# Gated cross-attention with a mixture of experts on eight cores: maxima, rows and weighted values in another order

## The chip, the cores and the metric

The kernel runs on one Trainium2 chip, on all 8 cores. Each core works on four of the 32 batches by itself; the cores exchange nothing. The metric is the device time in microseconds of the slowest core.

## The reference, cut to what matters

```python
x = x + tanh(g_xattn) * xattn(layernorm(x), ctx, ctx)        # x: 32 x 56 x 128, ctx: 32 x 1500 x 96
x = x + tanh(g_ffn)   * moe(layernorm(x))

def xattn(query, key, value):                                # 16 heads of 8 columns
    q, k, v = heads(query @ Wq + bq), heads(key @ Wk + bk), heads(value @ Wv + bv)
    attn = softmax(q @ k.T * 8 ** -0.5)                      # 56 queries x 1500 keys in each head
    return concat(attn @ v) @ Wo + bo

def moe(x):                                                  # 8 experts, the best 2 of each token
    gates = softmax(x @ Wg + bg), kept for the top 2 and normalised
    h = gelu(x @ W1[e] + b1[e])                              # 128 -> 512
    return sum_e gates[e] * (h @ W2[e] + b2[e])
```

## The kernel before, in words

The order of everything is written out by hand. Four engines run one list of jobs, each its own part of it, and semaphores tie them together. An engine works strictly in the order of its program: what stands behind a waiting instruction waits too.

**Units.** One batch has 16 heads and 56 queries, so 896 rows of scores, in two halves of 448 (`n` = 0, 1), over 12 tiles of 125 keys. A unit is one half and one tile: 24 units (steps 0 to 23) in each batch, 96 in all. `score_unit` (L1073) is two matmuls into one of three banks of `scores_ps`. ScalarE turns a unit into probabilities with one exponential (L704), in a ring of `SLOTS` buffers. `value_unit` (L1096) weighs the values of one unit with 4 matmuls (8 passes) that use 17 of the 128 columns each, into `pv_ps`. The value units are done in blocks: `weighed_after` (L389) lets `GROUP` = 6 of them follow the score unit of every sixth step, the last 6 follow the loop.

**Maxima.** The softmax subtracts a maximum of each row, and it is found ahead of time for the next batch: 21 maxima jobs in each batch (`max_job`), each one matmul of 500 columns on TensorE (L1037, three banks of `prep_ps`) and one reduction on VectorE (L755). The first 12 (0 to 11) belong to the first half, the other 9 (12 to 20) to the second. Behind the 12th and behind the 21st VectorE makes the negated maxima (`neg_max`, L763) and spreads them on a diagonal (`max_diag`, L768). A row job then turns the diagonal into a row, with one TensorE matmul (L1046) into `misc_ps`, and the row is copied into `q_quad` by ScalarE (L640), for batch 0 by VectorE (L778). `MAX_STEPS` gives the steps at which the maxima stand, `ROW_LAG` how many steps behind its last maximum a row job stands, and it is put first among the jobs of its step. I write max 1.11 for the maximum 11 of batch 1, row 1.0 for its first row job.

**Key and value jobs.** `key_job` projects the keys of a third of a batch (three matmuls, L1016 to L1019, for batches 2 and 3), `value_job` its values (8 passes, L1056). ScalarE reads both (L632, L654). `KEY_STEPS` and `VALUE_STEPS` place them.

**One bank for all of these.** Key, value and row jobs of the loop, and the jobs of the first token tile in batches 2 and 3 ("acc", "heads", "project", "tokens", "logits", "gates", "biases"), all write the one bank `misc_ps`. In order of the list, each waits until the job before it in that bank has been read:

```python
        for job in order:
            ...
                bank = FRONT_BANKS.get(job, "misc")
                bank_wait[job] = bank_read[bank]
                bank_read[bank] = read_of(job)
```

For a row job "read" is `rows_placed`, for a key `k_full_ready`, for a value `val_copied`, for "heads" `headsT_copied`.

**Front.** Ahead of the loop a list `FRONT` mixes the first 15 maxima of batch 0 with keys and values of batches 0 and 1, in banks named by `FRONT_BANKS`. VectorE needs row 0.0 placed before score unit 0 can start.

**Behind the loop.** The second token tile is finished on `misc_ps` (transposed, normalised, projected, second layer norm, gates), while TensorE multiplies the experts: `hidden` (L1159, 8 matmuls for an expert), `second` (L1179, 8 matmuls), `keep_hidden` (L895) and `add_expert` (L884) on VectorE, gelu on ScalarE.

In a step the score unit comes first, then a block of values if there is one, then the jobs. The steps of batches 0 and 2 of the old and the new order, as the lists give them (the maxima stand under the batch whose units run meanwhile):

```
           before                                     after
0.0-0.5    max 0.15 .. 0.20, value 1.1 at 0.2         max 0.15 .. 0.20, value 1.2 at 0.5
0.6        block, max 1.0, value 1.2                  max 1.0
0.7        row 0.1, max 1.1                           max 1.1
0.8        max 1.2                                    block, row 0.1, max 1.2
0.9-0.11   key 2.0, max 1.3, max 1.4                  key 2.0, max 1.3, max 1.4
0.12-0.13  block, max 1.5, max 1.6                    max 1.5 and 1.6, max 1.7
0.14-0.16  key 2.1, max 1.7, max 1.8                  key 2.1, max 1.8, block and max 1.9
0.17-0.19  max 1.9, block and max 1.10, max 1.11      max 1.10 and 1.11, nothing, max 1.12
0.20-0.21  key 2.2, row 1.0 and max 1.12              row 1.0 and key 2.2, max 1.13
2.3-2.5    max 2.18 and acc, max 2.19, 2.20 and heads max 2.19 and acc, max 2.20, nothing
2.6-2.7    block, max 3.0, row 2.1, 3.1 and project   max 3.0 and heads, row 2.1 and max 3.1
2.8-2.10   max 3.2, value 3.0, max 3.3                block, 3.2, value 3.0, 3.3 and project
2.13-2.14  max 3.6 and tokens, value 3.1              max 3.7, value 3.1
2.16-2.20  3.8, 3.9, block, 3.10, 3.11, value 3.2     block, 3.9 and tokens, 3.10 and 3.11, nothing,
                                                      3.12, row 3.0 and value 3.2
```

## Time and profile before

| | us |
|---|---|
| median of three runs | 142.79 (142.77 to 144.78) |
| the profiled execution | 142.4 |
| span of its cores, first to last instruction | 139.3 to 140.2 |
| from the first score unit (starts at 23.45) to the last block of values (starts at 111.32) | 87.9 |

The core read here is core 6, with a span of 140.2 us; some 2.2 us of the 142.4 lie around the span. TensorE's granted clock is 1.00 on all cores. In the timelines a matmul's start can be trusted and its end is modelled, so I measure TensorE from start to start.

### The profile page before, as it was taken

The page shows a single profiled execution, that of the slowest core. Times are in us where ns is not written, and L with a number is a line of the kernel's source. Part 1 is how long each engine was busy: PE and PEld are TensorE (multiplying, and loading weights), DVE is VectorE, ACT ScalarE, POOL GpSimd, SP SyncE. Part 2 cuts the span into 40 slices and gives each one's busy share as a digit, 9 for nine tenths or more (in the row PEclk, how much of TensorE's full clock was granted, in tenths as well). Part 3 has the DMA queues.
Part 4 walks back from the last instruction along what each step waited for, and adds up shares of the span by engine and source line. Part 5 has one row for each costly group of instructions (what it writes and reads, how often), then busy time and mean ns, then how long its engine had stood idle before and what let it go on. Part 6 is the DMA issues. An engine that isn't in the chain of part 4 may idle for free.

```text
span 140.1 us, 3737 instructions; the slowest of 8 cores (139.3 to 140.2 us)
## 1 busy us (share of the span) xinstructions
PE 127.2 (91%) x1478; PEld 107.7 (77%) x1478; DVE 90.5 (65%) x197; ACT 82.9 (59%) x172; POOL 56.2 (40%) x74
## 2 busy tenths in 40 slices
PE   6889987989998999997987979897999979999993
PEld 3237846978877987886875868786998969999992
DVE  5626998859866767357797647778843454577442
ACT  3176453859867779777764646875646792336400
POOL 5239979877948824963950200004000002400000
PEclk9999999999999999999999999999999999999999
DMA  4883579999950799300499989990000000000000
GB/s 104 173 248 93 130 133 247 231 230 231 218 150 7 163 194 226 80 5 0 84 204 226 203 213 304 299 319 22 0 5 0 5 0 0 5 2 16 0 0 16
DMA packets 5343, 16.75 MB, mean 120 GB/s; under 512 B 1231, under 2 KB 2476, under 8 KB 5326
## 3 DMA queue, kind: packets, MB, share of 16 engines
q1 hardware_dynamic: 5038, 16.25, 48.6%
q10 hardware_dynamic: 288, 0.27, 0.7%
q8 instruction: 11, 0.18, 0.6%
q14 instruction: 6, 0.05, 0.1%
HBM read 7.15 MB, written 0.11 MB: 52 GB/s over the span
## 4 chain that ended last, share of the span: by engine, by line
PE 72%; DVE 16%; issue 3%; DMA 3%; ACT 3%; SPq 1%; ACTq 0%
PE pv_ps L1105 14%; PE prep_ps L1037 12%; PE scores_ps L1092 11%; PE prep_ps L1191 10%; DVE part_max L755 9%; PE misc_ps L1056 5%; PE prep_ps L1175 5%; PE scores_ps L1175 5%; DMA ctx_gelu<-ctxT_dram 3%; DVE max_diag L768 3%; PE misc_ps L1046 2%; PE scores_ps L1010 1%; PE pv_ps L1010 1%; ACT key_full L632 1%; DVE neg_max L763 1%
## 5 line engine op out<-in xcount | busy, mean ns | idle before, releaser
L755 DVE TENSOR_REDUCE part_max<-prep_ps 128x1 f32<-128x500 f32 x84 | 52.7, 673 | 20.5 <-PE prep_ps L1037 20.1
L704 ACT ACTIVATE prob_all<-scores_ps 125x448 f32<-125x448 f32 x96 | 47.0, 547 | 17.6 <-PE scores_ps L1092 17.3
L1092 PE MATMUL scores_ps<-q_quad,keys 97*125 97x224 f32 x192 | 37.0, 281 | 0.5 <-DVE q_quad L778 0.5
L1092 PEld LDWEIGHTS scores_ps<-q_quad,keys 97*125 97x125 f32 x192 | 32.4, 188 | 4.4 <-issue 1.1
L1037 PE MATMUL prep_ps<-key_h,q_h 128*128 128x500 f32 x84 | 35.0, 428 | 0.4 <-DVE q_h L921 0.4
L1105 PE MATMUL pv_ps<-prob_all,val_gelu 125*17 125x112 f32 x768 | 21.5, 260 | 0.0
L1037 PEld LDWEIGHTS prep_ps<-key_h,q_h 128*128 128x128 f32 x84 | 15.7, 190 | 4.5 <-issue 2.9
L1105 PEld LDWEIGHTS pv_ps<-prob_all,val_gelu 125*17 125x17 f32 x768 | 17.5, 97 | 1.8
L540 POOL TENSOR_TENSOR key_l<-key_full,key_h 128x500 fp32r<-128x500 f32 x12 | 15.0, 1254 | 3.1 <-ACT key_full L632 2.4
L528 POOL TENSOR_TENSOR key_h<-key_full,zero 128x500 fp32r<-128x500 f32 x9 | 9.7, 1074 | 5.9 <-ACT key_full L632 5.9
L477 POOL TENSOR_TENSOR var_eps<-mean_var,ln_eps_c 112x1 f32<-112x1 f32 (+1 forms) x3 | 0.6, 193 | 27.8 <-DVE mean_var L745 27.8
L513 POOL TENSOR_TENSOR lexp<-euler,logit 112x8 f32<-112x8 f32 x2 | 3.3, 1652 | 20.8 <-DVE logit L841 20.8
L550 POOL TENSOR_TENSOR ctx_l<-ctx_gelu,ctx_h 97x500 fp32r<-97x500 f32 x6 | 7.6, 1259 | 7.4 <-ACT ctx_h L649 7.4
L1056 PE MATMUL misc_ps<-query_w,ctx_gelu 97*125 97x128 f32 x72 | 9.6, 275 | 0.9 <-DVE x2T L825 0.8
L1056 PEld LDWEIGHTS misc_ps<-query_w,ctx_gelu 97*125 97x125 f32 x72 | 8.9, 187 | 1.6 <-DVE x2T L825 1.0
L891 DVE SCALAR_TENSOR_TENSOR x_out<-prep_ps,gates_all,x_out 112x128 f32<-112x128 f32 x16 | 5.6, 348 | 5.7 <-PE prep_ps L1191 5.6
L654 ACT ACTIVATE val_gelu<-misc_ps 125x512 f32<-125x512 f32 x9 | 5.4, 599 | 5.6 <-PE misc_ps L1056 5.6
L1175 PE MATMUL prep_ps<-x2T,w 128*128 128x112 f32 x64 | 8.6, 277 | 0.0
L899 DVE TENSOR_TENSOR ctx_gelu<-prep_ps,later 128x448 f32<-128x448 f32 x8 | 5.0, 625 | 5.4 <-PE prep_ps L1175 5.3
L503 POOL TENSOR_TENSOR q_quad<-q_mix,query_w 96x224 fp32r<-96x224 f32 x16 | 8.5, 555 | 0.0
L1175 PEld LDWEIGHTS prep_ps<-x2T,w 128*128 128x128 f32 x64 | 7.8, 191 | 0.3 <-issue 0.2
L1191 PE MATMUL prep_ps<-w,ctx_gelu 128*112 128x128 f32 x64 | 8.0, 274 | 0.0
(121 smaller groups left out, 163.1 us busy)
## 6 DMA issues: line engine op xcount, KB each, us to landing
keys<-key_h SPq DMA_DIRECT2D x28, 187.5 KB, 4.5
w<-W_dram SPq DMA_DIRECT2D x8, 512.0 KB, 10.3
keys<-key_l SPq DMA_DIRECT2D x14, 187.5 KB, 4.3
ctx_gelu<-ctxT_dram SPq DMA_DIRECT2D x3, 562.5 KB, 6.3
ctx_gelu<-ctxT_dram SPq DMA_DIRECT2D x3, 187.5 KB, 4.4
keys<-key_h SPq DMA_DIRECT2D x4, 125.0 KB, 2.3
keys<-key_h SPq DMA_DIRECT2D x4, 62.5 KB, 2.0
keys<-key_l SPq DMA_DIRECT2D x2, 125.0 KB, 2.4
```

The lines of the kernel that those rows point to most:

```text
L503: last = nc.gpsimd.tensor_tensor(out=q_quad[b % 2][0:3 * QR, g].rearrange("p (h q) -> p h q", q=NQ), in0=q_mix[:, g:g + 1, tokens].to_broa ...
L528: nc.gpsimd.tensor_tensor(out=key_h[b % 2][:, GT * g:GT * g + GT].rearrange("c t p -> c (t p)"), in0=key_full[:, i % NG], in1=zero[:].to_b ...
L540: nc.gpsimd.tensor_tensor(out=key_l[b % 2][:, tiles].rearrange("c t p -> c (t p)"), in0=key_full[:, i % NG], in1=key_h[b % 2][:, tiles].re ...
L550: nc.gpsimd.tensor_tensor(out=ctx_l[:, i % 2], in0=ctxT[b % 2][:, GT * g:GT * g + GT].rearrange("c t p -> c (t p)"), in1=ctx_h[:, i % 2].b ...
L704: nc.scalar.activation(prob_of(u), scores_ps[0:KP, u % BANKS, 0:HALF], ACT.Exp, scale=SCALE).then_inc(exp_done, 1)
L755: nc.vector.reduce_max(part_max[:, m, g:g + 1], max_bank(b, i)[:, 0:CK], AX_X).then_inc(max_reduced, 1)
L1037: mm(max_bank(b, i)[:, 0:CK], q_h[b % 2][:].rearrange("p h q -> p (h q)")[:, m * P:(m + 1) * P], key_h[b % 2][:, GT * g:GT * g + GT], star ...
L1056: last = mm(bank[0:KP, t * D:(t + 1) * D], ctxT[b % 2][:, GT * g + t], wv_rows, start=True, stop=True)
L1092: last = mm(scores_ps[0:KP, u % BANKS, (g % 2) * QN:(g % 2 + 1) * QN], keys[0:KS, b % 2, g, t], q_quad[b % 2][0:KS, g], start=True, stop=True)
L1105: last = mm(pv_ps[VW * j:VW * j + VC, r * PQ:(r + 1) * PQ], val[b % 2][:, t, J * r + j, :], prob_of(u)[:, j * PQ:(j + 1) * PQ], start=(t = ...
L1175: last = mm(bank[:, sl * TP:(sl + 1) * TP], w1[:, e, sl * P:(sl + 1) * P], x2T[:, t * TP:(t + 1) * TP], start=True, stop=True)
L1191: last = mm(second_bank(k), gelu[t][:, e, sl * TP:(sl + 1) * TP], w2[:, e, sl * D:(sl + 1) * D], start=(sl == 0), stop=(sl == SL - 1))
```

## The change

It changes the tables of the order and a few lines of the tail. No operation is added or dropped.

- Values are weighed in blocks of 8 units (`GROUP`), so there are 12 blocks where there were 16; the ring of probabilities has 6 slots where it had 7.
- The steps of the maxima change. The first 12 of a batch now end at step 17 (before at 19), with two in each of the steps 12 and 17; one more maximum stands ahead of each batch.
- A row job stands 3 steps behind its last maximum (before 2).
- value 1.1 moves from step 2 of the loop into `FRONT`, behind row 0.0; value 1.0 moves ahead of row 0.0, into another bank; key 1.1 and max 0.10 change places; value 1.2 moves from step 6 to 5.
- "heads" moves from step 5 to 6, "project" from 7 to 10, "tokens" from 13 to 16.
- In the tail six `second` jobs instead of five stand ahead of the hidden jobs, the first two ahead of the transpose of the heads.

```diff
-    SLOTS = 7
+    SLOTS = 6
-    GROUP = 6
+    GROUP = 8
     FRONT = [("key", 0, 2), ("max", 0, 0), ("select",), ("max", 0, 1), ("max", 0, 2), ("value", 0, 0),
              ("max", 0, 3), ("max", 0, 4), ("value", 0, 1), ("max", 0, 5), ("max", 0, 6), ("value", 0, 2),
-             ("max", 0, 7), ("max", 0, 8), ("key", 1, 0), ("max", 0, 9), ("max", 0, 10), ("key", 1, 1),
-             ("max", 0, 11), ("key", 1, 2), ("max", 0, 12), ("max", 0, 13), ("row", 0, 0), ("value", 1, 0),
-             ("max", 0, 14)]
+             ("max", 0, 7), ("max", 0, 8), ("key", 1, 0), ("max", 0, 9), ("key", 1, 1), ("max", 0, 10),
+             ("max", 0, 11), ("key", 1, 2), ("max", 0, 12), ("max", 0, 13), ("value", 1, 0), ("row", 0, 0),
+             ("value", 1, 1), ("max", 0, 14)]
-                   ("key", 1, 1): "second", ("key", 1, 2): "pv", ("value", 1, 0): "pv", ("row", 0, 0): "misc"}
+                   ("key", 1, 1): "second", ("key", 1, 2): "pv", ("value", 1, 0): "first", ("value", 1, 1): "pv", ("row", 0, 0): "misc"}
-    SPREAD = (5, 6, 7, 8, 10, 11, 12, 13, 15, 16, 17, 18, 19, 21, 22, 23)
-    MAX_STEPS = {0: (0, 1, 2, 3, 4, 5, 6, 7, 8, 10, 11, 12, 13, 15, 16, 17, 18, 19, 21, 22, 23),
-                 1: (0, 1, 2, 3, 4) + SPREAD, 2: (0, 1, 2, 3, 4) + SPREAD, 3: (0, 1, 2, 3, 4, 5, 6)}
-    ROW_LAG = 2
+    NEXT = (6, 7, 8, 10, 11, 12, 12, 13, 15, 16, 17, 17)
+    MAX_STEPS = {0: (0, 1, 2, 3, 4, 5) + NEXT + (19, 21, 22, 23), 1: (0, 1, 2, 3, 4) + NEXT + (19, 21, 22, 23),
+                 2: (0, 1, 2, 3, 4) + NEXT + (19, 21, 22, 23), 3: (0, 1, 2, 3, 4, 5, 6)}
+    ROW_LAG = 3
     KEY_STEPS = (9, 14, 20)
-    VALUE_STEPS = {0: (None, 2, 6), 1: (2, 5, 11), 2: (9, 14, 20)}
-    ACC_STEP, HEADS_STEP, PROJECT_STEP, TOKENS_STEP = 3, 5, 7, 13
+    VALUE_STEPS = {0: (None, None, 5), 1: (2, 5, 11), 2: (9, 14, 20)}
+    ACC_STEP, HEADS_STEP, PROJECT_STEP, TOKENS_STEP = 3, 6, 10, 16
```

The tail on TensorE (VectorE's `add_expert` calls move in the same way):

```diff
             transpose_acc(1)
+            second(0)
+            second(1)
             transpose_heads(1)
-            second(0)
+            second(2)
             project(1)
-            second(1)
-            second(2)
             second(3)
+            second(4)
             transpose_tokens(1)
-            second(4)
+            second(5)
             make_logits(1)
             for e in range(NE):
                 hidden(1, e)
-                if e + 5 < NE:
-                    second(e + 5)
+                if e + 6 < NE:
+                    second(e + 6)
```

## Rows read from the trace of the kernel before

**Rows 1.** The page, part 1: busy time, share of the span, instructions

```profile
PE 127.2 (91%) x1478; PEld 107.7 (77%) x1478; DVE 90.5 (65%) x197; ACT 82.9 (59%) x172; POOL 56.2 (40%) x74
```

**Rows 2.** Waits of TensorE: in total, times, longest

```profile
PE misc_ps L1046 <- DVE max_diag L768: 3.0, 4, 0.8
```

**Rows 3.** Timeline (start, us, engine, line), a block of values after step 18

```profile
60.57 0.38 PE L1092 MATMUL scores_ps<-q_quad,keys 97*125 97x224 f32 x2
...
61.03 0.40 PE L1092 MATMUL scores_ps<-q_quad,keys 97*125 97x224 f32 x2
61.36 1.09 PEld L1105 LDWEIGHTS pv_ps<-prob_all,val_gelu 125*17 125x17 f32 x48
...
62.63 0.49 PE L1037 MATMUL prep_ps<-key_h,q_h 128*128 128x500 f32 x1
...
62.97 0.38 PE L1092 MATMUL scores_ps<-q_quad,keys 97*125 97x224 f32 x2
```

**Rows 4.** Timeline, max 1.10 to row 1.0 and its copy (steps 18 to 21)

```profile
39.82 0.49 PE L1037 MATMUL prep_ps<-key_h,q_h 128*128 128x500 f32 x1
...
40.35 1.26 DVE L755 TENSOR_REDUCE part_max<-prep_ps 128x1 f32<-128x500 f32 x2 [0.99 <-PE prep_ps L1037]
...
41.49 0.37 PE L1092 MATMUL scores_ps<-q_quad,keys 97*125 97x224 f32 x2
...
41.84 0.69 DVE L768 TENSOR_TENSOR max_diag<-neg_max,key_w 128x512 fp32r<-128x512 f32 x1
...
42.68 0.47 PE L1046 MATMUL misc_ps<-max_diag,ones_r 128*128 128x512 f32 x1 [0.81 <-DVE max_diag L768]
...
42.99 0.39 PE L1037 MATMUL prep_ps<-key_h,q_h 128*128 128x500 f32 x1
...
43.19 0.58 ACT L640 ACTIVATE q_quad<-misc_ps 1x512 fp32r<-1x512 f32 x1 [0.47 <-PE misc_ps L1046]
```

**Rows 5.** Timelines of TensorE and VectorE, batch 2, steps 0 to 7

```profile
68.51 0.49 PE L1037 MATMUL prep_ps<-key_h,q_h 128*128 128x500 f32 x1
...
69.04 2.43 DVE L755 TENSOR_REDUCE part_max<-prep_ps 128x1 f32<-128x500 f32 x4 [0.96 <-PE prep_ps L1037]
71.67 0.35 DVE L804 TENSOR_TENSOR heads<-misc_ps,den_inv 112x64 f32<-112x64 f32 x2
...
72.17 0.29 PE L1124 MATMUL misc_ps<-key_w,heads 112*128 112x112 f32 x1 [0.49 <-DVE heads L804]
...
73.90 0.26 DVE L813 COPY headsT<-misc_ps 128x112 f32<-128x112 f32 x1
...
74.63 0.39 PE L1037 MATMUL prep_ps<-key_h,q_h 128*128 128x500 f32 x1
...
75.83 0.44 PE L1130 MATMUL misc_ps<-later,headsT 128*112 128x128 f32 x2 [0.81 <-ACT q_quad L640]
```

**Rows 6.** Timeline of TensorE, batch 2, step 14: value 3.1 behind tokens

```profile
80.98 0.46 PE L1092 MATMUL scores_ps<-q_quad,keys 97*125 97x224 f32 x2
82.21 1.14 PE L1056 MATMUL misc_ps<-query_w,ctx_gelu 97*125 97x128 f32 x8 [0.77 <-DVE x2T L825]
```

**Rows 7.** Timeline of TensorE, batch 0, step 7: row 0.1 behind value 1.2

```profile
29.84 0.46 PE L1092 MATMUL scores_ps<-q_quad,keys 97*125 97x224 f32 x2
30.77 0.45 PE L1046 MATMUL misc_ps<-max_diag,ones_r 128*128 128x384 f32 x1 [0.47 <-ACT val_gelu L654]
```

**Rows 8.** Chain of waits (start, us, what), value 1.1 in step 2

```profile
25.04 0.88 PE misc_ps L1056 x8
```

**Rows 9.** Timeline of TensorE, batch 3, step 7: row 3.1

```profile
96.43 0.47 PE L1092 MATMUL scores_ps<-q_quad,keys 97*125 97x224 f32 x2
97.64 0.42 PE L1046 MATMUL misc_ps<-max_diag,ones_r 128*128 128x384 f32 x1 [0.74 <-DVE max_diag L768]
```

**Rows 10.** Timelines of GpSimd and VectorE in the front

```profile
19.51 1.25 POOL L540 TENSOR_TENSOR key_l<-key_full,key_h 128x500 fp32r<-128x500 f32 x1
...
20.19 1.12 DVE L768 TENSOR_TENSOR max_diag<-neg_max,key_w 128x512 fp32r<-128x512 f32 x1
```

More of the change, by code:

```diff
@@ L965, in _ @@
             normalise(1)
+            add_expert(0)
             copy_headsT(1)
+            add_expert(1)
             residual(1)
-            add_expert(0)
+            add_expert(2)
             norm_apply(1, 1, xn2, x1[:, 1])
-            add_expert(1)
+            add_expert(3)
             copy_tokens(1)
-            add_expert(2)
+            add_expert(4)
             for i in range(3):
                 gate(1, i)
-            add_expert(3)
-            add_expert(4)
+            add_expert(5)
             for e in range(NE):
-                if e + 5 < NE:
-                    add_expert(e + 5)
+                if e + 6 < NE:
+                    add_expert(e + 6)
                 if e % 2:
@@ L1262, in _ @@
                 hidden(1, e)
-                if e + 5 < NE:
-                    second(e + 5)
+                if e + 6 < NE:
+                    second(e + 6)
                 if e == NE - 2:
```

## Prediction, made before the changed kernel was run

> **What bounds the kernel now.** I read the page first: TensorE is busy for 91% of the span, VectorE for 65%, ScalarE for 59% [rows 1]. So the loop is TensorE's, and its price list is short. An ordinary step (score unit and one maximum) takes 0.46 us from score to score [rows 3], about half for each. What the table of busy times doesn't show is where TensorE stands still, so the waits came next: it waited for `max_diag` four times, 3.0 us in all [rows 2]. Then the timelines around each such place. They show two kinds of loss: a row job that waits for VectorE's chain, and a job that waits until `misc_ps` has been read. The change moves both, so nearly all of the sum is made there. The profiled execution took 142.4 us with a span of 140.2; the sum is made against that span and then carried to the median of 142.8, 0.4 above it.
>
> **Blocks of eight.** From the score ahead of a block (61.03) to the next (62.97) it is 1.94 us, 1.49 more than a step without one; the weight loads of its 48 passes take 1.09 [rows 3]. So a block costs 0.40 us beside its work. Four blocks fewer: 4 x 0.40 = **-1.6 us**. The trace shows no block of 64 passes; the gain is at most that 1.6, and nothing if the cost went with the passes. I take 1.6, since the row of loads is gapless and the cost stands at its two ends. The Trainium skill ("TensorEngine Tiling (Array Packing)", Key Properties) says that changing the tiling mode drains the engine; by that rule too the cost hangs on the number of blocks. The ring of 6 pairs of units is enough: the exponential that reuses a slot needs a value unit 12 back, and a block of eight leaves at most 8 undone.
>
> **Value 1.1 in the front.** A value job costs 0.88 [rows 8]. Ahead of score 0 TensorE waits for VectorE's chain anyway, so values 1.0 and 1.1 fit there: **-0.9**. What could eat it: key 1.1 now stands ahead of max 0.10, which reaches VectorE about 0.4 late. But its next `max_diag` took 1.12 us where its like took 0.69 [rows 4], while GpSimd's `key_l` ran until 20.76 [rows 10]; a start 0.4 later would meet the same end. So 0 to +0.4, and I take 0.
>
> **Waits that go.** Row 0.1 waited for the copy of value 1.2: 0.93 from the score ahead of it, 0.3 without a wait [rows 7]: **-0.6**. Value 3.1 waited for VectorE's copy of the tokens: 1.23 instead of 0.3 [rows 6]: **-0.9**; "tokens" has four steps to spare in its new place. "Project" waited for row 2.1 to be copied: it started 1.20 after the maximum ahead of it, 0.24 without a wait [rows 5]. In its new place it waits for the copy of value 3.0 instead, with only a score and a maximum between; ScalarE's copy costs about as much as that of a row, so some 0.4 stays: **-0.5**. Key 3.0 has a block between itself and row 1.1: **-0.2**. With the above: -4.7 us.
>
> **Rows 1.0, 2.0, 3.0: the chain gets longer.** Count from T, the first maximum behind a block. Now T = 39.82 (max 1.10). VectorE starts 0.53 later, two reductions end at 41.61, `max_diag` ends at 42.53, the row starts at 42.68 = T + 2.86. TensorE would have been ready at 41.71 (a score is about 0.22): it stands for 0.97 [rows 4]. After the change three maxima (1.9, 1.10, 1.11) stand behind the block of step 16, and VectorE takes 0.61 for each (four in 2.43) [rows 5]: row at T + 2.86 + 0.61 = T + 3.47. TensorE has less to do until then, as key 2.2 (0.7) is no longer in between: 0.34 to score 17 [rows 3], two maxima, scores 18 and 19, max 1.12, score 20: ready at T + 1.9. It stands for 1.57, 0.6 more. The lag of three units instead of two doesn't help, since the second reductions came nearer and the key left. Twice 0.6; the third time "tokens" puts its copy (about 0.27) into VectorE's chain and the old wait was shorter (0.8): 0.9. **+2.1.**
>
> **The key behind the row.** Row and key 2.2 are now neighbours in step 20, in one bank. The key must wait until ScalarE has copied the row: copy starts 0.51 after the row, takes 0.58, and a wake-up of 0.13 follows (as the row took after `max_diag`): key at row + 1.22. Without the wait the next job follows at + 0.31 [rows 4]. **3 x 0.9 = +2.7** (key 2.2, key 3.2, value 3.2). ScalarE is idle by then, so hardly more; nothing behind the key can run meanwhile. This is the largest single term.
>
> **Row 2.1 behind heads.** Behind T = 68.51 four reductions, denominators and heads follow, TensorE transposes at T + 3.66 [rows 5]. Old order: then a block, and row 2.1 met no wait. New order: no block until step 8. VectorE still has max 2.20, the negated maxima and diagonal (together 1.4), max 3.0 (0.6) and only then the copy of headsT (0.3), which row 2.1 needs free: T + 5.9. TensorE gets there at T + 4.2: **+1.7**.
>
> **Row 3.1.** It waited 1.0 us (97.64 - 96.43 - 0.22) [rows 9], with a block in between. Without it: five reductions and the chain end at T + 4.5, TensorE is there at T + 3.0: 1.5, **+0.5**.
>
> **Small ones.** Key 2.0 now follows row 0.1 with one maximum and a score between: +0.4. With five maxima in steps 10 to 13 TensorE reaches the third bank before VectorE (0.61 a piece against 0.45) has freed it: +0.4 in batch 0, where `bo_gated` comes too, and +0.4 in batch 2, where the residual does. Row 1.1 and value 2.2: +0.2. Together **+1.4**. In the tail the first two `second` jobs fill the 1.1 us in which TensorE waits for the heads, but the tokens then come 0.8 late and, with fewer `second` jobs between them, hidden jobs 5 to 7 overtake ScalarE's gelu: +0.3, between -0.7 and +0.8.
>
> Sum: -4.7 + 2.1 + 2.7 + 1.7 + 0.5 + 1.4 + 0.3 = **+4.0**, so a span of 144.2 and **146.9 us** at the median. DMA loads are far ahead in all of this, and I cost the later keys at nothing: their copies have 20 us until their batch.
>
> **Rivals.**
>
> *The hand-over is hidden (chance 0.21).* The 2.7 us behind the rows don't appear, or the long chains are partly paid back, because VectorE and ScalarE, rested in a stall, free banks sooner afterwards. For: each stall gives them 2 us. Against: beyond the known places TensorE hardly waits for them now, so there is little to pay back. Time 146.9 - 2.7 = 144.2.
>
> *Faster: the rows find their maxima ready (0.06).* That is what a greater lag would do if VectorE kept pace: the four old row waits (0.97 + 0.97 + 0.8 + 1.0 = 3.7) go, the gains of 4.7 stand, hand-over 2.7 and small ones 1.7 stay: 142.8 - 4.7 - 3.7 + 2.7 + 1.7 = 138.8. It decides once the chain behind the block is shorter than TensorE's 1.9 us, that is if three reductions took 0.3 us and not 1.83. Against it stands each row of L755. A weaker form of it, with half of the gain, falls to the rival above.
>
> *ScalarE becomes the bound (0.08).* Between two blocks stand now eight exponentials with up to three copies and two roundings, and TensorE can run only three banks ahead. For: such a copy takes 0.58 [rows 4] and comes where no block gives ScalarE time to catch up. Against: ScalarE is busy for 59% of the span [rows 1], and the stretches with copies hold TensorE's key and value jobs too. One copy uncovered in each of the batches 0 to 2 would add 3 x 0.58 = 1.7: 148.6.
>
> *VectorE and GpSimd collide (0.07).* If the diagonals on the path met a GpSimd operation as in the front, each would cost 0.43 [rows 4, 10] up to the 1.25 of the whole operation: for the six rows of the loop on the path +2.6 at 0.43: 149.5. Against: in the new places GpSimd has finished its keys about a microsecond before. The Trainium skill ("SBUF — State Buffer", Who interferes with whom) says that a VectorE operation with two SBUF inputs and a GpSimd operation that reads SBUF exclude each other for the whole instruction. By that rule the price is what is left of the GpSimd operation, and this trace agrees with its 1.12.
>
> **How the numbers follow.** The forecast has 0.58, and reaches from 145.7 to 148.3 (with the front at 0 to +0.4 and the tail at -0.7 to +0.8, and half of the gain of the blocks lost or not). About 2% is what a measurement can tell from no change here: 139.9 and 145.65. Slower is the forecast with the last two rivals: 0.58 + 0.08 + 0.07 = 0.73; the same 0.21; faster 0.06. The range from 144.0 to 149.0 leaves out the faster case, the collision and a part of the hidden hand-over.
>
> **What would show it.** TensorE's wait for `max_diag` grows from 3.0 us to about 7; the row of batch 1 starts some 3.5 us behind the first maximum after its block; L1016 follows its row after 1.2 us, ended by ScalarE's L640; row 2.1 waits 1.7 us for L813; the time from score to score over a block is 2.3 us; "project", value 3.1 and row 0.1 show hardly a wait. Wrong it would be if TensorE ran past a row without standing, or if the copy behind it ended sooner than I read from one row of before.

## Result and profile after: 9% slower

| | before | after |
|---|---|---|
| median, us | 142.78 (142.73 to 144.78) | 156.74 (155.76 to 156.99) |
| profiled execution, us | 142.4 | 156.56 |
| spans of its cores, us | 139.3 to 140.2 | 146.9 to 154.6 |
| granted TensorE clock, mean of a core | 1.000 | 0.922 to 0.977 |

The ratio is 1.092, with a 95% interval of 1.079 to 1.105. A time is the median of several executions, and a ratio, here and below, compares only executions that no slower state of a die disturbed. The forecast of 146.9 us had the direction, but the time lies 7.7 us above the top of its range.

In the list of cores (span and mean granted clock of each) the result already has its two halves:

```profile
core 0: 146.9 us, clock 0.977
core 1: 149.1 us, clock 0.961
core 2: 154.6 us, clock 0.922
...
core 7: 153.5 us, clock 0.933
```

All cores run the same program, yet they are up to 7.7 us apart, and the longest spans have the lowest clocks. Before, every core of the profiled execution had 1.000. That isn't always so: of 38 other executions of the kernel before, taken beside the experiments, 24 have at least one core at 0.988 or below, and the medians beside the experiments are 142.8 to 143.6 us; the 14 others have a median of 142.5. Where those falls stand isn't known, as only the profiled execution has a trace. The page (core 2, the slowest) has it in the clock row, to be read against [rows 1]:

```profile
PE 137.7 (89%) x1478; PEld 117.3 (76%) x1478; DVE 89.9 (58%) x197; ACT 83.5 (54%) x172; POOL 56.1 (36%) x74
...
PEclk9999999999857999995696899869789999999999
```

TensorE has the same 1478 instructions, and is busy for 137.7 us where it was 127.2. So the lost time isn't standing time alone: its work itself took longer. VectorE and ScalarE are busy for about as long as before, and for a smaller share.

**The schedule first, on core 0.** TensorE's timeline around the row of batch 1 (start, duration, instruction, idle time before it and what ended it); it answers to [rows 4]:

```profile
37.43 0.49 PE L1038 MATMUL prep_ps<-key_h,q_h 128*128 128x500 f32 x1
...
39.10 0.38 PE L1093 MATMUL scores_ps<-q_quad,keys 97*125 97x224 f32 x2
40.88 0.47 PE L1047 MATMUL misc_ps<-max_diag,ones_r 128*128 128x512 f32 x1 [1.40 <-DVE max_diag L768]
42.02 0.50 PE L1017 MATMUL misc_ps<-ctx_h,wk_h 97*128 97x500 f32 x1 [0.67 <-ACT q_quad L640]
...
43.05 0.60 PE L1093 MATMUL scores_ps<-q_quad,keys 97*125 97x224 f32 x2
43.44 0.65 PE L1038 MATMUL prep_ps<-key_h,q_h 128*128 128x500 f32 x1
43.89 0.59 PE L1093 MATMUL scores_ps<-q_quad,keys 97*125 97x224 f32 x2
44.28 0.65 PE L1038 MATMUL prep_ps<-key_h,q_h 128*128 128x500 f32 x1
44.73 0.59 PE L1093 MATMUL scores_ps<-q_quad,keys 97*125 97x224 f32 x2
```

(Every line of TensorE is one higher than before: L1047 is the row, L1017 the key, L1093 the scores.) The first half is the forecast: the row starts at T + 3.45 (forecast 3.47), the key 1.14 behind it (1.22). The second half isn't: behind the key a step from score to score takes 0.84 us (43.05, 43.89, 44.73), where it took 0.46 [rows 3].

**Then the clock.** The same place on core 2, in stretches of 1.5 us (busy time and instructions of PE, PEld, DVE, ACT, POOL, then granted clock, DMA share, GB/s):

```profile
40.50:42.00 1.50, 0.47 (x1) 0.19 (x1) 1.07 (x2) 0.38 (x2) 0.00 (x0) 0.90 0.21 77
42.00:43.50 1.50, 1.23 (x3) 1.06 (x4) 0.00 (x0) 0.22 (x1) 0.00 (x0) 0.50 0.00 0
...
45.00:46.50 1.50, 1.50 (x7) 1.32 (x6) 1.18 (x3) 1.04 (x2) 1.42 (x2) 0.50 0.00 0
46.50:48.00 1.50, 1.50 (x30) 1.23 (x33) 0.63 (x1) 0.59 (x2) 1.50 (x3) 0.50 0.06 11
48.00:49.50 1.50, 1.50 (x45) 1.28 (x36) 0.00 (x0) 0.12 (x1) 1.50 (x3) 0.83 0.92 188
```

Up to 42 TensorE worked for 0.47 of 1.50 us; the granted clock went from its upper level (1.00, 2.4 GHz) to the lower (0.50, 1.2 GHz), stayed there while TensorE was busy throughout, and came back in the last row. The Trainium skill ("TensorE: Matmul & The Clock Gate", Part 1) says it in one sentence: "the default state is throttled, and activity releases the throttle". These rows agree in the direction, 1.00 to 0.50 behind a stretch with little work. Core 2's chain of waits shows what that does to the work (start, duration, what):

```profile
42.27 0.79 PE misc_ps L1017
...
44.29 0.45 PE prep_ps L1038
...
46.81 2.49 PE pv_ps L1106 x64
...
49.94 0.24 PE prep_ps L1038
```

A maximum takes 0.45 where it takes 0.24 again at the end; the block of 64, caught in part, 2.49. I call such a stretch at the lower level a fall. Core 2 has five, at rows 1.0, 2.0, 2.1, 3.0 and 3.1; core 0 has two, at rows 1.0 and 3.0. If TensorE is busy while the clock is low, the loss is the span times what its mean clock lacks: (1 - 0.922) x 154.6 = 12.1 us on core 2, (1 - 0.977) x 146.9 = 3.4 us on core 0. Taken off, the eight spans are 142.5 to 145.5 us, around the forecast's 144.2. That was the theory, and the experiments test it.

**A sharper measure.** The time of a core from its first score to its last transpose of `acc` leaves out the start, when loads arrive, and the tail. I call it the loop. Each number is the difference of two starts in the core's timeline (core 0 before: 112.69 - 22.63). With the clock kept the cores of one kernel agree in it within 0.15 us, so it separates the order from the clock:

| kernel (experiments below) | loop, cores that kept the clock in it | the others |
|---|---|---|
| before | 90.04 to 90.16 (8 cores) | |
| after | none | 97.38 to 104.89 |
| after, stalls filled (short) | 94.43 to 94.47 (8) | |
| same, hand-over not filled | 94.52 to 94.59 (8) | |
| after, key in step 19 | 89.73 to 89.79 (6) | 91.34, 92.94 |
| before, blocks of eight | 93.30 (2) | 94.79 to 99.17 |
| before, front and tail of the change | 88.89 to 89.01 (8) | |
| best order | 84.72 to 84.79 (8) | |
| best order, key behind the row | 87.69 to 87.74 (3) | 89.17 to 89.41 |

### The profile page after: what moved, and what is told of

The parts are those of the page before. It is cut to its first block, busy times and chain, and to the rows that moved or that the text cites. A ratio compares the mean times of both kernels' runs of the same rounds, so it can differ in the third digit from the quotient of the medians.

```text
span 154.6 us, 3739 instructions; the slowest of 8 cores (146.9 to 154.6 us)
## 1 busy us (share of the span) xinstructions
PE 137.7 (89%) x1478; PEld 117.3 (76%) x1478; DVE 89.9 (58%) x197; ACT 83.5 (54%) x172; POOL 56.1 (36%) x74
## 4 chain that ended last, share of the span: by engine, by line
PE 75%; DVE 15%; DMA 3%; ACT 3%; issue 2%; POOL 0%; SPq 0%
PE pv_ps L1106 16%; PE prep_ps L1038 12%; PE scores_ps L1093 11%; DVE part_max L755 8%; PE prep_ps L1192 8%; PE prep_ps L1176 5%; PE misc_ps L1057 5%; PE scores_ps L1176 5%; DMA ctx_gelu<-ctxT_dram 3%; PE misc_ps L1047 2%; DVE max_diag L768 2%; PE misc_ps L1017 2%; PE pv_ps L1011 1%; ACT q_quad L640 1%; PE pv_ps L1057 1%
## 5 line engine op out<-in xcount | busy, mean ns | idle before, releaser
L704 ACT ACTIVATE prob_all<-scores_ps 125x448 f32<-125x448 f32 x96 | 48.1, 546 | 23.0 <-PE scores_ps L1093 22.2
L1093 PEld LDWEIGHTS scores_ps<-q_quad,keys 97*125 97x125 f32 x192 | 36.0, 207 | 4.9 <-issue 1.1
L1093 PE MATMUL scores_ps<-q_quad,keys 97*125 97x224 f32 x192 | 39.1, 299 | 0.5 <-ACT val_gelu L654 0.5
L1038 PE MATMUL prep_ps<-key_h,q_h 128*128 128x500 f32 x84 | 36.5, 457 | 0.6 <-DVE q_h L921 0.4
L1106 PE MATMUL pv_ps<-prob_all,val_gelu 125*17 125x112 f32 x768 | 25.0, 292 | 0.0
L1106 PEld LDWEIGHTS pv_ps<-prob_all,val_gelu 125*17 125x17 f32 x768 | 21.2, 111 | 2.3 <-ACT prob_all L704 0.6
L1038 PEld LDWEIGHTS prep_ps<-key_h,q_h 128*128 128x128 f32 x84 | 16.6, 206 | 4.7 <-issue 2.3
L1047 PE MATMUL misc_ps<-max_diag,ones_r 128*128 128x512 f32 (+1 forms) x8 | 3.6, 454 | 7.0 <-DVE max_diag L768 4.3
L1057 PEld LDWEIGHTS misc_ps<-query_w,ctx_gelu 97*125 97x125 f32 x64 | 8.0, 190 | 1.5 <-ACT q_quad L640 1.0
L1176 PE MATMUL scores_ps<-x2T,w 128*128 128x112 f32 x64 | 7.9, 277 | 0.0
```

The costliest lines, as they stand in the source:

```text
L704: nc.scalar.activation(prob_of(u), scores_ps[0:KP, u % BANKS, 0:HALF], ACT.Exp, scale=SCALE).then_inc(exp_done, 1)
L1038: mm(max_bank(b, i)[:, 0:CK], q_h[b % 2][:].rearrange("p h q -> p (h q)")[:, m * P:(m + 1) * P], key_h[b % 2][:, GT * g:GT * g + GT], star ...
L1057: last = mm(bank[0:KP, t * D:(t + 1) * D], ctxT[b % 2][:, GT * g + t], wv_rows, start=True, stop=True)
L1093: last = mm(scores_ps[0:KP, u % BANKS, (g % 2) * QN:(g % 2 + 1) * QN], keys[0:KS, b % 2, g, t], q_quad[b % 2][0:KS, g], start=True, stop=True)
L1106: last = mm(pv_ps[VW * j:VW * j + VC, r * PQ:(r + 1) * PQ], val[b % 2][:, t, J * r + j, :], prob_of(u)[:, j * PQ:(j + 1) * PQ], start=(t = ...
L1176: last = mm(bank[:, sl * TP:(sl + 1) * TP], w1[:, e, sl * P:(sl + 1) * P], x2T[:, t * TP:(t + 1) * TP], start=True, stop=True)
```

## The experiments

**Theory:** the standing time is as forecast, and the other 10 us are the clock, which falls where TensorE has stood too long. **Rivals:** the 10 us come from the schedule (blocks, ring, banks), and the clock only follows; or any low clock here is a disturbance of the chip that has nothing to do with the order of the work.

### Fill the stalls

`fill` runs matmuls whose result nobody uses, in the score bank that is free, ahead of the rows and between row and key:

```diff
+            def fill(u, n):
+                pe.wait_ge(exp_done, u - 1)
+                for _ in range(n):
+                    mm(scores_ps[:, (u + 1) % BANKS, 0:256], key_w[:, 0:P], key_w[:, 0:256], start=True, stop=True)
 ...
+                    if job[0] == "row":
+                        fill(u, {(1, 0): 6, (2, 0): 6, (2, 1): 6, (3, 0): 6, (3, 1): 5}.get(job[1:], 0))
+                    elif k and jobs_after(u)[k - 1][0] == "row" and u % STEPS == 20:
+                        fill(u, 3)
```

> The changed kernel, with idle time of TensorE filled: in front of the rows 1.0, 2.0, 2.1, 3.0 and 3.1 five or six extra matmuls (2 passes of 256 columns each, into the bank of the next score unit, which overwrites them), and three between the rows of step 20 and the key or value job behind them. Every wait and every order stays as in the changed kernel; the extra results are used by nobody. Theory 1 (the long stalls make TensorE's clock fall from 2.4 to 1.2 GHz, and what lies between the forecast and the result is time at the low clock): mean granted clock 1.00 on all cores, all spans within 1 us of each other, 143 to 145, median 145.5 to 147. Theory 2 (the clock falls for another reason, such as the blocks of 64 passes, and the stalls are only its neighbours): clock stays at 0.92 to 0.98, time 155 to 158.

152.58 us, ratio 1.070 (1.064 to 1.076), and a granted clock of 1.00 (0.999 on one core). The clock was kept, but the filling was longer than the stall. From TensorE's timeline on core 0:

```profile
39.13 2.86 PE L1078 MATMUL scores_ps<-key_w 128*128 128x256 f32 x12
41.64 0.58 PE L1047 MATMUL misc_ps<-max_diag,ones_r 128*128 128x512 f32 x1
```

The six matmuls are 12 passes of 0.21 us: 2.5 us in a gap of 1.6, and the row has no wait left. So the dose was wrong: the time is above the 145.5 to 147 that was expected, and proves little. The clock already says something, as the blocks of 64 passes are all there. The same with 128 columns:

> The filled kernel again, as the extra matmuls of e1_filled were twice as long as meant (12 passes of 256 columns took 2.5 us and put off the row): now 128 columns each, so 12 passes should take 1.3 us and end before the row's diagonal is ready. Every wait stays. Theory 1 (the forecast's waits are right, and all the rest of the loss is time at the low clock, which follows the long stalls): clock 1.00 on all cores, spans 143 to 145, median 145.5 to 147. Theory 2 (the clock follows something else, e.g. the larger blocks): 155 or more, or a clock below 0.98.

**146.41 us**, ratio 1.023 (1.019 to 1.027), granted clock 1.00 on all eight cores, spans 143.6 to 144.7. From TensorE's timeline on core 3, the slowest:

```profile
38.23 0.50 PE L1038 MATMUL prep_ps<-key_h,q_h 128*128 128x500 f32 x1
...
40.26 1.60 PE L1078 MATMUL scores_ps<-key_w 128*128 128x128 f32 x12
41.68 0.47 PE L1047 MATMUL misc_ps<-max_diag,ones_r 128*128 128x512 f32 x1
41.99 0.83 PE L1078 MATMUL scores_ps<-key_w 128*128 128x128 f32 x6
42.83 0.50 PE L1017 MATMUL misc_ps<-ctx_h,wk_h 97*128 97x500 f32 x1
...
43.61 0.38 PE L1099 MATMUL scores_ps<-q_quad,keys 97*125 97x224 f32 x2
...
44.06 0.38 PE L1099 MATMUL scores_ps<-q_quad,keys 97*125 97x224 f32 x2
```

Row at T + 3.45, key 1.15 behind it: the order of the changed kernel to a hundredth, with useless work where it stood still. Nothing is earlier, and the kernel is 10.3 us faster, since the steps behind take 0.45 and not 0.84; the loop takes 94.45 us on every core. Blocks, ring, banks and order are those of the changed kernel, and in all four executions all eight cores kept 1.00; every execution of the changed kernel had every core below 0.99. This decides it against both rivals: the useful schedule costs about what was forecast, and the 10 us are the clock. Then the same without the dummies between row and key:

```diff
-                        fill(u, 3)
+                        fill(u, 0)
```

> e1b_filled_short without the three extra matmuls behind the rows 1.0, 2.0 and 3.0: the stalls ahead of the rows are filled, those of the hand-over (0.7 us) are empty. If the clock answers to the standing still as a whole, with the long stall ahead as its main part: clock 1.00, 146.4 as e1b_filled_short. If the hand-over's stall by itself is enough: falls behind rows 1.0, 2.0, 3.0, 148 to 153.

146.49 us, ratio 1.025 (1.017 to 1.032), clock 1.00 on all cores. A wait of 0.72 to 0.77 us at the hand-over, by itself, lowered no core's clock in three places; the loop grows by 0.1.

### Move the key away from the row

The third key and value one step ahead of the row instead of behind it:

```diff
-    KEY_STEPS = (9, 14, 20)
-    VALUE_STEPS = {0: (None, None, 5), 1: (2, 5, 11), 2: (9, 14, 20)}
+    KEY_STEPS = (9, 14, 19)
+    VALUE_STEPS = {0: (None, None, 5), 1: (2, 5, 11), 2: (9, 14, 19)}
```

> The changed kernel with the third key or value job of a batch at step 19 instead of 20, ahead of the row and not behind it. The stall before the row shrinks from 1.57 by the key's 0.7, the hand-over of 0.9 goes: 3 x 1.6 = 4.8 us less of standing still. Theory 1 (stalls above some 2 us in a row cost clock): clock back to 1.00 around steps 20 of batches 0 to 2, only row 2.1 and row 3.1 may still cost some; median 139.5 to 143. Theory 2 (clock has another cause): 156.7 - 4.8 = 152, clock still 0.93 to 0.98. The row must now wait for the copy of the key (about 0.7), which takes some of it back under both.

144.62 us, ratio 1.013 (1.005 to 1.021): two numbers changed, 12 us gained, though not down to the 139.5 to 143 expected. TensorE's waits on core 0 (in all, times, longest):

```profile
PE misc_ps L1047 <- DVE max_diag L768: 2.0, 3, 0.7
PE misc_ps L1047 <- DVE headsT L813: 1.5, 1, 1.5
...
PE misc_ps L1047 <- DVE logit L837: 1.1, 1, 1.1
```

The row waits 0.71 where it waited 1.40, the hand-over is gone, and no core's clock falls behind row 1.0, 2.0 or 3.0. The loop takes 89.75 us at full clock, 4.7 less than in the filled kernel; three rows with 0.7 less of waiting and 0.7 less of hand-over are 4.2 of it. Core 1 (clock 0.975, loop 92.94) fell behind rows 2.1 and 3.1, whose waits are still there, and it sets the time of this execution.

With `KEY_STEPS` and `VALUE_STEPS[2]` ending in 22 the full chain stall stays, and only the second wait goes:

> The changed kernel with the third key or value job at step 22, two steps behind the row and no longer its neighbour. The stall ahead of the row stays (1.5 us), the hand-over behind it goes (3 x 0.75). If it takes both stalls together to bring the clock down at these three places: clock 1.00 there, a fall at row 2.1 or 3.1 on some cores as in e2_key19, median 144 to 147. If the 1.5 us ahead of the row are enough: falls behind rows 1.0 and 3.0 as in the changed kernel, 149 to 154. Rival (the hand-over is only a neighbour of the fall): same as the latter.

148.48 us (148.01 to 149.25), spans 141.1 to 145.2: between the two times expected. The row still waits 1.40, alone, and behind row 1.0 the clock stayed at 1.00 on all eight cores. Nor did it fall behind row 2.0. But core 6 fell behind row 3.0, where the wait was 1.47 and as much alone; and it fell at row 2.1 (a wait of 1.91) on three cores (3, 4 and 6), and behind row 3.1 on core 3.

### One part alone, in the kernel before

Blocks of eight alone:

```diff
-    SLOTS = 7
+    SLOTS = 6
-    GROUP = 6
+    GROUP = 8
```

> The kernel before with blocks of eight and a ring of 6 alone (GROUP 8, SLOTS 6). Theory 1 (a block costs 0.40 us beside its passes, so four fewer save 1.6; but the blocks at steps 18 no longer stand ahead of rows in the same way): 141 to 143, clock 1.00. Theory 2 (blocks of 64 passes are what lowers the clock): above 145 with a clock under 0.99. Row 0.1 and row 3.1 lose the block at step 6 that hid part of their chain, so at most 0.5 to 1 us of the gain is given back.

151.44 us, ratio 1.058 (1.048 to 1.069): a plain miss of that expectation. The blocks stand elsewhere, and a block had covered a wait. TensorE's timeline at row 3.1, first core 2 (clock 1.000, span 142.6), then core 1 (0.954, 149.4):

```profile
98.61 0.41 PE L1046 MATMUL misc_ps<-max_diag,ones_r 128*128 128x384 f32 x1 [2.20 <-DVE max_diag L768]
98.86 1.04 PE L1175 MATMUL prep_ps<-x2T,w 128*128 128x112 f32 x8
```

```profile
102.42 0.66 PE L1046 MATMUL misc_ps<-max_diag,ones_r 128*128 128x384 f32 x1 [2.20 <-DVE max_diag L768]
102.88 1.88 PE L1175 MATMUL prep_ps<-x2T,w 128*128 128x112 f32 x8
```

The same 2.20 us of waiting, and behind it 8 passes of 112 columns take 1.04 us on the one core and 1.88 on the other. The standing alone made core 2's loop 3.2 us longer than before (93.30), in spite of the 1.6 that the blocks save; the clock added up to 5.9 more. So the longer blocks need other steps around them to be worth anything. The expectation had a second theory for a time above 145 and a clock under 0.99, that blocks of 64 passes themselves lower the clock. It isn't that: cores 2 and 4 kept 1.000 with these blocks, and so did all cores of the filled kernel.

The hand-over alone, by one number each: the third key and value of the kernel before in step 21, behind its row.

```diff
-    KEY_STEPS = (9, 14, 20)
-    VALUE_STEPS = {0: (None, 2, 6), 1: (2, 5, 11), 2: (9, 14, 20)}
+    KEY_STEPS = (9, 14, 21)
+    VALUE_STEPS = {0: (None, 2, 6), 1: (2, 5, 11), 2: (9, 14, 21)}
```

> The kernel before with the third key or value job at step 21 instead of 20, so behind its row with only a maximum between. Ahead of the row TensorE stands 0.97 + 0.74 = 1.7 us, behind it some 0.7 more, with 0.5 us of work between them: 3 x 1.4 = +4.3 us of standing still. Theory 1 in the form that every such pair lowers the clock: 149 to 153 with a clock of 0.94 to 0.99. Theory 1 in the form that it needs a longer stall: 146.5 to 147.5, clock 1.00. If the clock has nothing to do with stalls: 147, clock 1.00.

154.63 us, ratio 1.084 (1.074 to 1.093), slower than the 149 to 153 expected for a lower clock. Taking the key out from ahead of the row lets TensorE reach the row earlier, so the row's wait grew to 1.49, and the key behind it waits for ScalarE too. Core 2 and core 3 of the profiled execution:

```profile
44.55 0.67 PE L1046 MATMUL misc_ps<-max_diag,ones_r 128*128 128x512 f32 x1 [1.49 <-DVE max_diag L768]
45.01 0.62 PE L1037 MATMUL prep_ps<-key_h,q_h 128*128 128x500 f32 x1
```

```profile
42.02 0.47 PE L1046 MATMUL misc_ps<-max_diag,ones_r 128*128 128x512 f32 x1 [1.49 <-DVE max_diag L768]
42.33 0.39 PE L1037 MATMUL prep_ps<-key_h,q_h 128*128 128x500 f32 x1
43.16 0.50 PE L1016 MATMUL misc_ps<-ctx_h,wk_h 97*128 97x500 f32 x1 [0.45 <-ACT q_quad L640]
```

A maximum of 0.62 us against 0.39, behind the same wait. On cores 1 and 2 the clock fell as the row began, before the second wait. Four cores (1, 2, 6 and 7) also fell once at the first score unit, which these two numbers don't touch. Still, two numbers in the old kernel bring most of the slowdown.

The front and the tail of the change alone (its `FRONT`, banks, `VALUE_STEPS[0]` and the order of the tail, in the kernel before):

> The kernel before with the changed front (value 1.1 ahead of the loop, value 1.2 at step 5) and the changed tail, nothing else. Forecast's terms: front -0.9 (to -0.5), row 0.1 behind value 1.2 some -0.6 less (the value is a step earlier), tail +0.3 (-0.7 to +0.8): 141.0 to 142.6, clock 1.00. In the profile the first score unit starts at 23.5 and the second tile's hidden jobs show whether the tail gained.

141.96 us, ratio 0.990 (0.986 to 0.994), clock 1.00. This part is a gain of 1.4 us (1% of the comparison's 143.5), small, but its interval leaves out 1.000; the loop has 1.2 of it, the tail 0.26.

"Heads" back in step 5 of the changed kernel:

```diff
-    ACC_STEP, HEADS_STEP, PROJECT_STEP, TOKENS_STEP = 3, 6, 10, 16
+    ACC_STEP, HEADS_STEP, PROJECT_STEP, TOKENS_STEP = 3, 5, 10, 16
```

> The changed kernel with the transpose of the heads of batch 2 at step 5 instead of 6. VectorE then copies headsT ahead of max 3.0 and not behind it, so row 2.1 waits 0.6 us less (1.5 to about 0.9). If only the standing counts: 156.7 - 0.6 = 156. If the stall of 1.5 us at row 2.1 also brought the clock down behind it on some cores (as on core 2, low from 82.5 to 86), that fall goes or gets rarer: 153 to 155.5, and the granted clock of the slow cores rises by about 0.015.

152.63 us (149.93 to 153.53), 4.1 less than the changed kernel. The wait for `headsT` (1.5) is gone from the list and that for `heads` rose from 0.2 to 0.7: 1.0 us less of standing. No core falls behind row 2.1 any more. The rest fits falls that are gone, but the spread of the runs is too wide to split it.

### An order without long stalls

```diff
-    NEXT = (6, 7, 8, 10, 11, 12, 12, 13, 15, 16, 17, 17)
-    MAX_STEPS = {0: (0, 1, 2, 3, 4, 5) + NEXT + (19, 21, 22, 23), 1: (0, 1, 2, 3, 4) + NEXT + (19, 21, 22, 23),
-                 2: (0, 1, 2, 3, 4) + NEXT + (19, 21, 22, 23), 3: (0, 1, 2, 3, 4, 5, 6)}
-    ROW_LAG = 3
-    KEY_STEPS = (9, 14, 20)
-    VALUE_STEPS = {0: (None, None, 5), 1: (2, 5, 11), 2: (9, 14, 20)}
-    ACC_STEP, HEADS_STEP, PROJECT_STEP, TOKENS_STEP = 3, 6, 10, 16
+    NEXT = (5, 6, 7, 8, 10, 11, 12, 12, 13, 15, 15, 16)
+    MAX_STEPS = {0: (0, 1, 2, 3, 4, 5) + NEXT + (17, 19, 21, 22, 23), 1: (0, 1, 2, 3) + NEXT + (17, 19, 21, 22, 23),
+                 2: (0, 1, 2, 3) + NEXT + (17, 19, 21, 22, 23), 3: (0, 1, 2, 3)}
+    ROW_STEPS = (20, 8)
+    KEY_STEPS = (10, 15, 18)
+    VALUE_STEPS = {0: (None, None, 5), 1: (2, 5, 12), 2: (12, 14, 19)}
+    ACC_STEP, HEADS_STEP, PROJECT_STEP, TOKENS_STEP = 2, 6, 10, 15
```

The rows stand in fixed steps (20 and 8), the first four steps behind its last maximum, the second five (three in batch 0), with the third key ahead of the row; the blocks of eight, front and tail of the change stay. `bo_gated` moves on VectorE from step 12 to step 20. A first version had the rows in step 21, "tokens" in 16, value 3.1 in 15 and left `bo_gated` alone:

> The changed kernel with blocks of eight, its front and its tail, but with the chains put under blocks: the last first-half maximum stands right behind the block of step 16 and its row at step 21, with the third key at 18; the second half ends at step 3 and its row stands behind the block of step 8; keys at 10 and 15, acc at step 2. If the waits for the rows are what was lost and the block price and the front gain as forecast, nearly all row waits (3.7 us in the kernel before) go too: 142.8 - 1.6 - 0.9 - 3.7 - 0.6 (row 0.1) - 2 (heads, project, tokens) + 1 for maxima that wait for a bank = 135 to 138, clock 1.00. If VectorE's pace takes back what the rows give: 139 to 142.

140.75 us, ratio 0.980 (0.972 to 0.988); on core 0 a maximum in step 12 waited 0.93 for a bank that VectorE, busy with `bo_gated`, had not read. The clock fell behind this one wait on cores 0 and 1. With that mended:

> best1 with the places mended that its trace shows: the gated bias on VectorE (1.1 us, between maxima at step 12 of batch 0, where TensorE stood 0.93 us for a bank and one core's clock fell) moves to step 20; the first row of a batch at step 20 instead of 21, so that its copy is there before the next batch's first score unit (0.5 us each); tokens at 15 and value 3.1 at 14 (0.66 us). Together 0.9 + 3 x 0.4 + 0.6 = 2.7 us at most, and no stall of a microsecond is left, so the clock should stay at 1.00 on all cores: 137.5 to 139. If another wait takes their place: 139 to 141.

**137.39 us, ratio 0.958 (0.953 to 0.963)**, clock 1.000 on seven cores and 0.999 on one, spans 133.8 to 135.9. TensorE's waits on core 3, its slowest:

```profile
PE misc_ps L1198 <- POOL prob_all L553: 1.3, 1, 1.3
PE pv_ps L1010 <- DMA ctx_gelu<-ctxT_dram: 1.2, 1, 1.2
PE scores_ps L1092 <- ACT prob_all L703: 0.6, 3, 0.3
...
PE misc_ps L1046 <- ACT val_gelu L653: 0.5, 1, 0.5
...
PE misc_ps L1046 <- DVE max_diag L767: 0.2, 1, 0.2
```

The wait for `max_diag`, 3.0 us before [rows 2], is 0.2, and one row waits 0.5 for a value's copy; the two long waits left are in the tail and in the front. The loop takes 84.8 us, 5.3 less than before. And then the hand-over put back into it, by two numbers:

```diff
-    KEY_STEPS = (10, 15, 18)
-    VALUE_STEPS = {0: (None, None, 5), 1: (2, 5, 12), 2: (12, 14, 19)}
+    KEY_STEPS = (10, 15, 20)
+    VALUE_STEPS = {0: (None, None, 5), 1: (2, 5, 12), 2: (12, 14, 20)}
```

> best2 with the third key or value job at step 20, right behind the row, instead of 18: the hand-over of the bank alone, three times, with no long stall ahead of the row (the row then waits for the chain some 0.3 to 0.6 us, as the key no longer stands ahead of it). The term as forecast is 0.9 a piece, the changed kernel's trace shows 0.7 to 0.8. Standing alone: 137.4 + 3 x 0.8 + 3 x 0.4 = 140.5 to 141.5 with the clock at 1.00. If such a pair of sub-microsecond stalls also costs clock: 142.5 to 147, clock below 0.99 on several cores.

141.36 us, ratio 0.987 (0.979 to 0.995): 4.0 us lost. It is a time expected for standing alone, yet five cores fell. Core 7, the slowest, waits 0.86 for the row and 0.68 for the key, and its clock falls once, behind them (stretches as above):

```profile
42.00:43.50 1.50, 1.50 (x8) 1.33 (x7) 0.13 (x1) 0.92 (x2) 0.25 (x1) 0.66 0.00 0
43.50:45.00 1.50, 1.50 (x8) 1.32 (x6) 1.22 (x2) 1.04 (x3) 1.42 (x2) 0.50 0.00 0
45.00:46.50 1.50, 1.50 (x43) 1.26 (x45) 0.68 (x1) 0.69 (x2) 1.50 (x3) 0.70 0.05 11
```

What the clock lacks in these rows is (0.34 + 0.50 + 0.30) x 1.5 = 1.7 us. The loop gives both prices cleanly: 84.77 without the hand-over, 87.71 with it on the three cores that kept the clock (standing time, 2.9), 89.17 to 89.41 on the five that had one fall (**1.5 to 1.7 a fall**). Of the 2.9 the waits of the three keys and values are 3 x 0.67 = 2.0; the rest are waits of the rows (0.85, 0.46 and 0.45), which the key no longer fills.

## Why the prediction was wrong

**The step that failed** is the price of a stall of TensorE, in every term that has one. "It stands for 1.57, 0.6 more", "3 x 0.9 = +2.7", "+1.7" for row 2.1: each wait was priced as the time in which TensorE stands, and the work behind it at the durations of the kernel before. The profile of before has the clock at 9 in all 40 slices, and its longest waits for the row chains are about 1 us, so no row there has a price for a fall; but the range should not have taken the upper level for given in a kernel whose waits were forecast to more than double. Missing was one term: 1.5 us for a fall (core 0 with two: 97.38 against 94.45 filled), more where the clock stays low longer, as on core 2, whose five falls cost 104.89 - 94.45 = 10.4 us; and the slowest core counts: 156.7 - 146.4 = 10.3 us. The direction was no luck: with the clock kept the schedule is still slower, by 2.3%, and 146.4 is 3.9 above the 142.5 of the executions of before in which no core fell, against the +4.0 forecast.

The terms that the sum had, on core 0 of the changed kernel:

| step | forecast | measured |
|---|---|---|
| rows 1.0, 2.0: start behind T | 3.47 | 3.45, 3.45 |
| stall ahead of row 1.0 | 1.57 | 1.56 (40.88 - 39.10 - 0.22) |
| row 3.0 behind T | 3.74 | 3.63 |
| key behind its row | 1.22 | 1.14 |
| row 2.1 behind T | 5.9 | 5.72 |
| row 3.1 behind T | 4.5 | 4.49 |
| score to score over a block | 2.3 | 2.29 to 2.30 |
| waits under `max_diag`'s name | about 7 | 6.9, under three names |
| tail, from the transpose of `acc` to the last `add_expert` | +0.3 | -0.26 (23.95 against 24.21) |
| loop, clock at 1.00 (+4.0 without the tail's 0.3) | +3.7 | 94.45 - 90.10 = +4.35 (stalls filled) |
| whole span, clock at 1.00 | 144.2 | 143.6 to 144.7 (stalls filled) |

- *Blocks of eight, -1.6.* A block of 48 passes took 1.49 us [rows 3], one of 64 takes 2.29 - 0.45 = 1.84. The two give 0.022 us for a pass and 0.44 for a block whatever its length, so the gain went by the number of blocks, as taken. Not foreseen, since never costed by itself: the blocks' new places. Alone in the kernel before they uncover waits.
- *Value 1.1 in the front, -0.9, and row 0.1, -0.6.* In the kernel before, this part made the loop 1.15 us shorter, not 1.5. With it the tail gained 0.26 where +0.3 was forecast.
- *Waits that go.* Row 0.1 starts right behind its block; "project" waits 0.33 (0.4 stays, said the text).
- *Key 2.0 behind row 0.1, +0.4:* about 0.36. *The third bank, +0.4 twice:* one wait of 0.21 in batch 2.
- *The sum itself:* 142.8 + 4.0 is 146.8, and the terms named with the range reach from 145.9 to 148.6, not from 145.7 to 148.3. Both slips are small beside the 10 us.
- *The wait for `max_diag`* is split: 4.3 us under its own name, 1.5 under `headsT` (row 2.1) and 1.1 under `logit` (row 3.1).

**The rivals.** *The hand-over is hidden:* no; the key or value job waits 0.67 for ScalarE in each of the batches 0 to 2 and starts 1.14 behind its row, 0.83 later than the 0.31 without a wait, where 0.9 was forecast. *The rows find their maxima ready:* no, 1.40 us of waiting. *ScalarE becomes the bound:* no; TensorE's list of waits on core 0 has none for an exponential. *VectorE and GpSimd collide:* not in the changed kernel, where every diagonal of the loop takes 0.69 or 0.56 us as before. It shows in the best order: on core 0 the diagonal of row 1.0, from 39.65, takes 1.11, 0.42 longer, with 0.56 us of GpSimd's `key_l` still to run. The front of before agrees with that (0.43 longer, with 20.76 - 20.19 = 0.57 to run), so the price was somewhat below what was left of the GpSimd operation, by which the prediction reckoned.

**What stays open:** which core falls. Core 4 of the changed kernel had the waits of core 0 at row 1.0 (1.39 and 0.67), and its clock stayed. An order that makes the key independent of the row's copy by a bank of its own wasn't tried.

## What to carry to other kernels

A wait of the engine that bounds the kernel costs its length plus what it does to the clock of the work behind it: where a change gives TensorE a wait of a microsecond or two close together, let the range reach to where some steps behind them take twice their duration (here 1.5 to 2.1 us a fall, times the falls of the worst core). If a kernel comes out slower than its schedule explains, read span and granted clock of every core first, then fill the stalls with useless matmuls of a measured length: that separates the order from the clock in one run. A job that needs a buffer which was just written belongs ahead of the one that writes it, or a few steps behind, not next to it; here moving it was worth 4 us in the best kernel and 12 in the changed one.

## What the hardware showed that was not expected

**The length of a wait alone doesn't tell whether the clock falls.** One profiled execution of each kernel, eight cores each:

| kernel | waits at row 1.0, us | cores whose clock fell at rows 1.0, 2.0, 3.0 |
|---|---|---|
| changed kernel | 1.40 and 0.67 | 5, 2, 8 |
| same, heads in step 5 | 1.39 and 0.68 | 5, 0, 6 |
| before, key in step 21 | 1.49 and 0.44 | 5, 2, 6 |
| best order, key behind the row | 0.85 and 0.67 (0.46 and 0.67 at the others) | 5, 0, 0 |
| changed, key in step 22 | 1.40 | 0, 0, 1 |
| before, front and tail of the change | 0.81 | 0, 0, 0 |
| changed, key in step 19 | 0.71 | 0, 0, 0 |
| changed, rows filled | 0.72 | 0, 0, 0 |

At these rows a second wait close behind the first makes falls far more frequent: 15 of 24 in the changed kernel, 1 of 24 with the key in step 22. But it isn't needed: at row 3.1 of the changed kernel TensorE waits once, for 1.1 us, and six cores of eight fell; first core 0, which kept its clock there, then core 4:

```profile
103.16 0.43 PE L1047 MATMUL misc_ps<-max_diag,ones_r 128*128 128x384 f32 x1 [1.11 <-DVE logit L837]
103.42 1.04 PE L1176 MATMUL prep_ps<-x2T,w 128*128 128x112 f32 x8
```

```profile
101.92 0.43 PE L1047 MATMUL misc_ps<-max_diag,ones_r 128*128 128x384 f32 x1 [1.09 <-DVE logit L837]
102.18 1.72 PE L1176 MATMUL prep_ps<-x2T,w 128*128 128x112 f32 x8
```

The same wait brought down one core with the key in step 19, one with it in step 22, and none with the heads in step 5. A single 0.93 us brought down two cores (first version of the best order), and 2.20 us at row 3.1 five (blocks alone). In these executions single waits of up to 0.81 us brought down no core, and single waits of 0.93 to 2.20 us between none and six: above that the length alone doesn't decide, and what does stays open. As cores with the same waits differ, the slowest of eight (154.6) is so much worse than the typical one (149.0, the middle of the spans).

**Without a fall the loop is a clockwork.** Cores that keep the clock agree within 0.15 us in 85 to 94, so effects of 0.2 us can be read from a single execution, where the time of the slowest core scatters by 1 to 2.

**A filling matmul of 256 columns** became two passes of 0.21 us each (2.5 us for 12), one of 128 columns two of 0.12 (1.42 for 12), while a maximum, one pass of 500 columns, takes 0.24 from start to start. Hence the first filling was so much too long.
